# Two graph-attention layers: picks in another PSUM bank, lists ahead of the folds, the last turn's weights ahead of the rows, resident rows written by ScalarE

## The diff under test

Layer 0 alone is touched. The picks write to `ps_L` instead of `ps_X`, and TensorE no longer waits for a list before it transposes rows. VectorE does `bounded` ahead of `attended` and `listed_quad` ahead of both folds, ScalarE `reaches` and TensorE `picks` ahead of the rows. In the last quad, ScalarE's `exponentials` and `weights_turned` and TensorE's `prob_turned` and `sums` of the last turn stand ahead of the rows of the quad before. The normalized rows that layer 1 adds (`x1_all`) were copied by a transfer from `xn`; now ScalarE computes them a second time into place (`rows_kept`), and the store's semaphore counts 16 a quad instead of 32. SyncE's wait for `s_mean` is gone.

```diff
@@ -218,6 +218,7 @@
         s_xTc = sem("s_xTc")
         s_h = sem("s_h")
         s_hc = sem("s_hc")
+        s_x1 = sem("s_x1")
         s_st = sem("s_st")
         s_out = [sem(f"s_out{i}") for i in range(2)]
 
@@ -288,14 +289,12 @@
 
             def store(r, odd):
                 if at_least(r, 1):
-                    sp.wait_ge(s_st, r * 32)
+                    sp.wait_ge(s_st, r * 16)
                     apart(sp)
                 sp.wait_ge(s_hc, r + 1)
                 apart(sp)
                 sp.dma_start(table_quads[bass.ds(r, 1), :, :, :].rearrange("q i g d -> (q i) g d"),
                              hrow[0:G, odd, :, :]).then_inc(s_st, 16)
-                sp.dma_start(x1_all[0:G, bass.ds(r, 1), :, :].rearrange("i q g d -> i (q g) d"),
-                             xn[0:G, odd, :, :]).then_inc(s_st, 16)
 
             def step(q, odd):
                 if at_least(q, 2):
@@ -308,12 +307,11 @@
             for q in range(2):
                 load_turned(q, q)
                 load_rows(q, q)
-            sp.wait_ge(s_mean, 1)
             in_quads(sp, step)
             for r in range(NQ - 2, NQ):
                 store(r, r % 2)
 
-            sp.wait_ge(s_st, 32 * NQ)
+            sp.wait_ge(s_st, 16 * NQ)
             end = last_turn(sp)
             sp.wait_ge(s_mst, end * 16 + 32)
             apart(sp)
@@ -406,7 +404,7 @@
 
             in_quads(pool, gather_quad)
 
-            pool.wait_ge(s_st, 32 * NQ)
+            pool.wait_ge(s_st, 16 * NQ)
             end = last_turn(pool)
             with pool.Fori(0, pool.snap((end + 1) // 2)) as cc:
                 for h in range(2):
@@ -566,8 +564,6 @@
 
             def rows_normalized(layer, r, odd):
                 act.wait_ge(s_rstd[layer], r + 1)
-                if layer == 0 and at_least(r, 2):
-                    act.wait_ge(s_st, (r - 1) * 32)
                 if layer == 1 and at_least(r, 2):
                     act.wait_ge(s_out[odd], halved(act, r) * 16)
                 for g in range(Q):
@@ -586,7 +582,17 @@
                     nc.scalar.activation(xnT[:, :], ps_X[:, 0:Q * G], ACT.Copy, accum_out=xsum[:, bass.ds(r, 1)]
                                          ).then_inc(s_xTc, 1)
 
+            def rows_kept(r, odd):
+                for g in range(Q):
+                    last = nc.scalar.activation(x1_all[0:G, bass.ds(r, 1), g, :].rearrange("i o d -> i (o d)"),
+                                                y[0:G, odd, g, :], ACT.Identity,
+                                                scale=rstd[0:G, odd, g:g + 1], bias=shifts[0:G, odd, g:g + 1])
+                last.then_inc(s_x1, 1)
+
             def rows_out(r, odd):
+                if at_least(r, 2):
+                    act.wait_ge(s_st, moved(act, r, -1) * 16)
+                    apart(act)
                 act.wait_ge(s_h, r + 1)
                 for half, source in ((0, ps_X[0:G, 0:2 * WX]), (1, ps_T[0:G, 1, 0:2 * WX])):
                     hx = source.rearrange("i (g w) -> i g w", g=2)
@@ -607,14 +613,18 @@
                     locals_of(moved(act, q, 2))
                 if below(q, NQ - 1):
                     queries(moved(act, q, 1))
+                else:
+                    exponentials(hi)
+                    weights_turned(0, hi)
+                if below(q, NQ - 2):
+                    reaches(moved(act, q, 2))
                 if at_least(q, 1):
                     rows_normalized(0, moved(act, q, -1), 1 - odd)
                     rows_turned(moved(act, q, -1))
+                    rows_kept(moved(act, q, -1), 1 - odd)
                     rows_out(moved(act, q, -1), 1 - odd)
                 if below(q, NQ - 1):
                     sums_from_mean(0, moved(act, q, 1), 1 - odd)
-                if below(q, NQ - 2):
-                    reaches(moved(act, q, 2))
 
             locals_of(0)
             reaches(0)
@@ -626,11 +636,10 @@
             queries(0)
             in_quads(act, quad0)
             end = last_turn(act)
-            exponentials(end)
-            weights_turned(0, end)
             rows_normalized(0, NQ - 1, (NQ - 1) % 2)
             rows_turned(NQ - 1)
             rows_out(NQ - 1, (NQ - 1) % 2)
+            rows_kept(NQ - 1, (NQ - 1) % 2)
             act.wait_ge(s_mean, 2)
             nc.scalar.copy(mean1[:, 0:D], ps_X[:, 0:D]).then_inc(s_meanc, 1)
             act.wait_ge(s_meanc, 2)
@@ -676,7 +685,7 @@
                     rows_normalized(1, moved(act, q, -2), odd)
                     store_output(moved(act, q, -2), odd)
 
-            act.wait_ge(s_st, 32 * NQ)
+            act.wait_ge(s_st, 16 * NQ)
             differences(1)
             in_quads(act, quad1)
             weights_turned(1, end)
@@ -717,7 +726,7 @@
                     pe.wait_ge(s_picked, t)
                     for u in range(TILES):
                         k, g = u // Q, u % Q
-                        here = ps_X[:, 64 * u:64 * u + LOC]
+                        here = ps_L[:, 64 * u:64 * u + LOC]
                         nc.tensor.matmul(here, reached[:, g, k * P:(k + 1) * P], local[:, g, :], start=True, stop=False)
                         last = nc.tensor.matmul(here, ones_b[:, :], local[:, g, :], start=False, stop=True)
                     last.then_inc(s_pick, 1)
@@ -780,7 +789,6 @@
 
             def rows_turned(r, odd):
                 pe.wait_ge(s_xn[0], r + 1)
-                pe.wait_ge(s_list, moved(pe, r, 3) if below(r, NQ - 3) else NQ)
                 for g in range(Q):
                     last = nc.tensor.transpose(ps_X[:, g * G:(g + 1) * G], xn[0:G, odd, g, :], ident[0:G, 0:G])
                 last.then_inc(s_xT, 1)
@@ -805,12 +813,15 @@
                 pe.wait_ge(s_ptc[0], hi * 2 + 2)
                 if below(q, NQ - 1):
                     queries(moved(pe, q, 1), 1 - odd)
+                else:
+                    prob_turned(0, hi, last_one=True)
+                    sums(0, hi)
+                if more:
+                    picks(moved(pe, q, 2))
                 if at_least(q, 1):
                     rows_turned(moved(pe, q, -1), 1 - odd)
                     rows_out(moved(pe, q, -1))
                     pe.wait_ge(s_hc, q)
-                if more:
-                    picks(moved(pe, q, 2))
 
             locals_of(0)
             picks(0)
@@ -829,8 +840,6 @@
             queries(0, 0)
             in_quads(pe, quad0)
             end = last_turn(pe)
-            prob_turned(0, end, last_one=True)
-            sums(0, end)
             rows_turned(NQ - 1, (NQ - 1) % 2)
             rows_out(NQ - 1)
             pe.wait_ge(s_hc, NQ)
@@ -925,7 +934,7 @@
                     nc.vector.tensor_tensor(real[:, :, :], place[:, :, :], tot[:, :].unsqueeze(1).to_broadcast([P, K2, Q]),
                                             ALU.is_lt)
                     dve.wait_ge(s_pick, t + 1)
-                    pick = ps_X[:, :].rearrange("p (u w) -> p u w", u=TILES)
+                    pick = ps_L[:, :].rearrange("p (u w) -> p u w", u=TILES)
                     nc.vector.tensor_tensor(rank[:, :], place[:, :, :].rearrange("p k g -> p (k g)"),
                                             pick[:, :, C + 1:C + 2].rearrange("p u o -> p (u o)"), ALU.subtract)
                     dve.drain()
@@ -1064,17 +1073,15 @@
                 quad_turns(0, q, odd)
                 scans = below(q, NQ - 3)
                 j = moved(dve, q * 2, 6)
+                if below(q, NQ - 2):
+                    bounded(moved(dve, q, 2))
                 if at_least(q, 1):
                     attended(0, moved(dve, q, -1), 1 - odd)
-                if scans:
-                    fold(j, (2 * odd + 6) % (NS // 2), 0)
-                if below(q, NQ - 2):
-                    bounded(moved(dve, q, 2))
-                if scans:
-                    fold(moved(dve, j, 1), (2 * odd + 7) % (NS // 2), 1)
                 if below(q, NQ - 2):
                     listed_quad(moved(dve, q, 2))
                 if scans:
+                    fold(j, (2 * odd + 6) % (NS // 2), 0)
+                    fold(moved(dve, j, 1), (2 * odd + 7) % (NS // 2), 1)
                     counted()
 
             def finish(layer, end):
@@ -1103,7 +1110,7 @@
                 if at_least(q, 1):
                     attended(1, moved(dve, q, -1), 1 - odd)
 
-            dve.wait_ge(s_st, 32 * NQ)
+            dve.wait_ge(s_x1, NQ)
             in_quads(dve, quad1)
             finish(1, end)
```

## What the kernel has to compute

```python
# layer 0
scores = jnp.where(adj > 0, einsum('md,de,ne->mn', x, weight, input), NEG_PAD)
x1 = layernorm(x + softmax(scores / 0.07, axis=1) @ input)
# layer 1
h = x1 @ W
e = leaky_relu((h @ a1)[:, None] + (h @ a2)[None, :])
out = layernorm(x1 + softmax(where(adj > 0, e, NEG_INF), axis=1) @ h)
```

## Baseline

| what | value |
| --- | --- |
| time, median of 3 runs | 852.93 us (849.34 to 853.04) |
| the profiled execution's own time | 847.31 us |
| its span | 845.5 us |
| busy, share of the span | VectorE 59%, GpSimd 52%, PE 38%, ScalarE 37% |
| transfers of the software queue (loads, gathers) | 99.46 MB, 56.9% of 16 engines' span |
| copy `x_all<-xn` | 14 transfers of 220.0 KB |
| layer 0 | from the start to about 600 us |

### One profiled run, no edit

One profiled execution on the slowest core, in us unless ns is written; L12 is line 12 of the kernel. 1 busy time (PEld: TensorE's weight loads), 2 busy tenths in 40 slices (PEclk: granted clock), 3 DMA queues, 4 the chain that ended last, 5 costly groups with the idle time before them and its releaser, 6 DMA issues.

```text
span 845.5 us, 11676 instructions
## 1 busy us (share of the span) xinstructions
PE 322.5 (38%) x1866; PEld 279.1 (33%) x1867; DVE 499.5 (59%) x1427; ACT 315.7 (37%) x850; POOL 441.0 (52%) x475
## 2 busy tenths in 40 slices
PE   0034053252443524435244254344053444435422
PEld 0033043252333414425244244333053443334422
DVE  4565627858667686785866862332036556556564
ACT  0011033233342433423334235222066566466563
POOL 3007356766657575576665844500465544545543
PEclk9997565665656656566565665665567555565565
DMA  9999999999989999999999522200322222222265
GB/s 264 216 222 220 227 233 212 220 216 227 220 193 226 210 221 221 215 218 217 232 219 210 125 57 62 68 15 23 89 66 49 71 65 62 61 64 67 63 59 57
DMA packets 47356, 126.41 MB, mean 150 GB/s; under 512 B 8088, under 2 KB 32840, under 8 KB 40012
## 3 DMA queue, kind: packets, MB, share of 16 engines
q0 software_dynamic: 19328, 99.46, 56.9%
q1 hardware_dynamic: 19362, 19.68, 8.1%
q10 hardware_dynamic: 8618, 6.76, 2.7%
HBM read 190.03 MB, written 9.96 MB: 237 GB/s over the span
## 4 chain that ended last, share of the span: by engine, by line
DVE 22%; issue 20%; POOL 17%; DMA 13%; PE 9%; DVEq 9%; ACT 6%; ACTq 3%; POOLq 1%; SPq 0%
POOL st_mask L387 6%; POOL st_rows L378 6%; DVE scan_buf L890 6%; DMA scan_buf<-in_adjT 4%; DMA st_rows<-in_feat,idx_f 4%; POOL st_rows L422 4%; DMA st_mask<-in_adjT,idx_m 3%; PE ps_S L775 3%; DVE tmax L959 2%; ACT scan_buf L520 2%; PE ps_T L742 2%; DMA st_rows<-table,idx_h 2%; DVEq L891 2%; DVE y L1033 2%; DVE stats L1038 1%
## 5 line engine op out<-in xcount | busy, mean ns | idle before, releaser
L387 POOL DMA_INDIRECT st_mask<-in_adjT,idx_m x112 | 166.2, 1484 | 41.3 <-issue 29.9
L890 DVE TENSOR_TENSOR scan_buf<-scan_buf 128x5488 bf16<-128x5488 bf16 (+2 forms) x84 | 153.3, 1825 | 26.0 <-DMA scan_buf<-in_adjT 21.5
L422 POOL DMA_INDIRECT st_rows<-table,idx_h x128 | 121.6, 950 | 49.2 <-issue 36.2
L378 POOL DMA_INDIRECT st_rows<-in_feat,idx_f x112 | 110.2, 984 | 41.6 <-issue 29.9
L959 DVE TENSOR_REDUCE tmax<-ps_S 110x4 f32<-110x1024 f32 x28 | 34.3, 1225 | 147.5 <-PE ps_S L776 104.9
L342 POOL DMA_DIRECT2D scan_buf<-in_adjT x56 | 31.5, 584 | 109.6 <-issue 55.8
L574 ACT ACTIVATE xn<-y,shifts,rstd 110x128 f32<-110x128 f32 x112 | 46.3, 490 | 106.9 <-DVE shifts L1059 106.9
L754 PE MATMUL ps_O<-V,probT 128*110 x480 | 77.9, 329 | 21.4 <-ACT probT L529 21.2
L754 PEld LDWEIGHTS ps_O<-V,probT 128*110 128x110 f32 x480 | 71.7, 220 | 26.4 <-issue 26.4
L845 PE MATMUL ps_S<-ident,scan_buf 128*110 128x128 f32 x120 | 29.3, 426 | 115.8 <-ACT scan_buf L652 115.8
L742 PE MATMUL ps_T<-ident,prob 110*128 110x110 f32 x240 | 51.0, 393 | 42.8 <-ACT prob L505 41.2
(11 more groups left out here) (144 smaller groups left out, 783.7 us busy)
## 6 DMA issues: line engine op xcount, KB each, us to landing
scan_buf<-in_adjT POOLq DMA_DIRECT2D x56, 1347.5 KB, 17.3
masks<-fill ACTq DMA_DIRECT2D x16, 220.0 KB, 11.3
fill<-masks SPq DMA_DIRECT2D x16, 220.0 KB, 2.5
x_all<-in_feat SPq DMA_DIRECT2D x1, 3136.0 KB, 15.0
table<-hrow SPq DMA_DIRECT2D x14, 223.4 KB
xT_sb<-in_xT SPq DMA_DIRECT2D x14, 220.0 KB, 7.3
xres<-in_x SPq DMA_DIRECT2D x14, 220.0 KB
x_all<-xn SPq DMA_DIRECT2D x14, 220.0 KB
```

Of the source, the lines that this page charges most:

```text
L378: pool.indirect_dma_start(out=st_rows[:, 0, u, 0:D], out_offset=None, in_=feat, in_offset=bass.IndirectOffsetOnAxis(idx_f[:, u:u + 1].bitc ...
L387: pool.indirect_dma_start(out=st_mask[:, u, :], out_offset=None, in_=adjT, in_offset=bass.IndirectOffsetOnAxis(idx_m[:, u:u + 1].bitcast(U ...
L422: pool.indirect_dma_start(out=st_rows[:, 1 - h, u, :], out_offset=None, in_=table, in_offset=bass.IndirectOffsetOnAxis(idx_h[:, h, u:u + 1 ...
L890: nc.vector.tensor_tensor(units[:, :, 0:keep], units[:, :, 0:keep], units[:, :, w - keep:w], ALU.max)
```

## Timing with the edit

New time over old: 0.9589, so faster.

The changed kernel takes 816.36 us (median of four runs, 813.75 to 820.37), the kernel before 852.16 us beside it: ratio 0.9589, 95% interval 0.9543 to 0.9636, or 35.8 us less. The two profiled executions lie only 26.9 us apart (847.31 and 820.37 us: a quick one of before, the slowest of after), so the traces account for about 27 us and the remaining 9 us lie in executions that left no trace. By "the maxima" of a quad I mean VectorE's first instruction on its scores, `tmax`.

The account below looks back on a forecast made before the run. The prediction took the transfer engines to bound layer 0 during the loads; 10 (copy) + 10 (behind the loads) + 12 (last turn) + 1 (end wait) = 33 us, 853 to 820 us, range 798 to 836 in 8 cases of 10.

Parts of the forecast that it names:

- The transfer engines bound layer 0 while the adjacency is loaded: Layer 0 during loads: transfer share 1.02 in 35.30 us a quad, so the early list and free bank buy little.
- Behind the loads, two quads of about 5 us: Layer 0 after the loads: nothing hides the list any more, so two quads gain about 5 us each, 10 us.
- The removed copy gives 1 us a quad and 1 us at the end, 11 us: Layer 0's row copy, 220 KB a quad: 10 us over some ten quads, plus 1 us of VectorE's wait at the end.
- ScalarE's four extra activations: Layer 0, ScalarE: they fit into the 2.2 us for which it waits for TensorE's products, so they cost nothing.
- The last turn's weights ahead of the rows, 12 us: End of layer 0: exponentials ahead of the rows let the last merge begin near 568 instead of 580.59; 12 us counted.
- Load buffers come free later and the stream may run dry: Layer 0's loads, counter-case: buffers free some 3.5 us later a quad; 35 us lost against 23 won, about 865 us; slower: 0.04.

## Review

### Why the time came out as predicted, though the step on the transfers failed

The forecast was 820 us, 33 us less; measured were 816.36, 35.8 less. **The main cause is two changes of order: the list ahead of the folds, together with the picks' own bank, is worth 17.2 us by itself, the last turn ahead of the older rows 12.5 us.** The copy taken from the transfers adds 5.4 us, each of the three measured alone in the kernel before.

- **"The transfer engines bound layer 0 while the adjacency is loaded": wrong, and the step that failed.** The early list was therefore given nothing in some ten quads; alone, with its bank, it shortened ordinary ones from 34.1 to 36.5 us each to 31.6 to 33.5 without a byte less. The whole change takes 32.13 us for an ordinary quad at a share of 1.02 of the transfer engines; with half the loads it kept 32.13 us at 0.53, and with half the folding it fell to 30.90 at 1.03. A share near 1 says that packets are under way all the time, not that the work waits for them. The Trainium skill (Perfetto Trace Analysis, Identifying the Most-Contended Engine) judges transfers by HBM utilization instead of occupancy, as 16 engines make occupancy misleading; here too the share misled, with 32.13 us at 1.02 and at 0.53. Transfers do count elsewhere: half the loads brought the first scores 17.4 us sooner and took 14.5 us out of the next ten quads, most of it from the long ones. The kernel before was not run with fewer loads.
- **What did bound it** is a chain over two quads, which the kernel before shows in VectorE's timeline:

```profile
465.08 1.23 DVE L959 TENSOR_REDUCE tmax<-ps_S 110x4 f32<-110x1024 f32 x1 [5.00 <-PE ps_S L776]
...
493.51 0.17 DVE L949 TENSOR_SCALAR grow<-grow 128x8 f32<-128x8 f32 x1
...
499.18 1.22 DVE L959 TENSOR_REDUCE tmax<-ps_S 110x4 f32<-110x1024 f32 x1 [4.54 <-PE ps_S L776]
```

From the maxima at 465.08 to the list at 493.51 it is 28.4 us. The list before it was written at 458.95, its gathers followed, and their scores were taken at 499.18, 40.2 us later. Together 68.7 us for two quads, 34.3 each. Two such stretches add up to two periods whatever sets them; that they are one chain is seen at its joints, where GpSimd stood for 5.70 us until the list was done and VectorE for 4.54 us until the scores were, and in the shorter quads of the kernel with the early list alone. The change brings the list to 15.4 us behind the maxima (391.41 to 406.77); VectorE's own work then sets 32.1 us (25.8 us of instructions with short pauses between them), so only 2 to 3 us of GpSimd's former 5.7 us of standing were to be had per quad, and GpSimd now stands 7.1 us for a fold without harm.
- **"Behind the loads, two quads of about 5 us": mis-sized.** The last three quads gave 2.3 us with the lists alone, 3.6 in the whole change. The 5 us were GpSimd's whole idle time before a gather (5.70 us). But the gather also waits for TensorE's transposes, which in the kernel before ended at 457.23 us (455.26 + 1.97), while GpSimd began at 460.87, so at most 3.6 us hung on the list. With the list early, GpSimd still stands as long behind the loads, now for the transposes; timeline of the kernel after:

```profile
509.41 0.19 POOL L372 COPY idx_f<-lists 128x8 int32 x1 [7.11 <-PE ps_T L774]
```

The first of the three quads still folds and came to VectorE's 32.2 us, from 34.1. In the other two, without folds, VectorE waits 14.1 and 18.0 us for scores; they went from 30.9 to 29.1 and stayed at 27.9.
- **"The removed copy gives 1 us a quad and 1 us at the end, 11 us": mis-sized.** It gave 5.4 us. Its trace shows 2.0 at the end, where the first gather waits for one transfer instead of two, and no gain over the quads with loads (346.2 us against 345.2); some 3 us are not located. ScalarE's four extra activations cost nothing that shows, as was forecast.
- **"The last turn's weights ahead of the rows, 12 us": right, 12.5 us.** In the whole change the last merge began 7.9 us behind the running maxima instead of 20.5, VectorE's wait for the last sums fell from 13.35 to 0.76 us, and the older rows ran beside the last normalization.
- **"Load buffers come free later and the stream may run dry": did not happen** in net, though GpSimd's loads do wait for the folds now. A different loss came: single quads are longer, up to 40.4 us, and in the longest TensorE waits 12.30 us for the rows that feed the next queries.

So it is partly luck that the sum held: 7.7 us too much were credited behind the loads and 5.6 to the copy, against some 15 us from the list in the quads with loads, which were put at nothing (17.2 less 2.3; the two traces, which lie only 9.3 us apart, show 7.8 of it).

### What to carry to other kernels

Before a stretch is called bound by transfers, compare it with one that has none of them: if its period hardly changes, a chain of waits or one engine's own work sets it. Follow such a chain until it comes back to the same instruction, over two stages if need be, and divide; the gain of a shortened chain ends where the next engine's own work begins. An engine's idle time is not what the removal of one wait gives back, if a second condition is met hardly sooner. At the end of a stage, work for the last item belongs ahead of work for the item before it, if both are ready and only the first is on the chain.

### What was unexpected of the hardware

A small transfer suffers from a stream that does no harm to the period of most quads. The turned rows of a quad, 220 KB by SyncE's queue, landed a median of 6.6 us after issue before and 33.2 us after the change (transfers issued from 160 to 450 us); with the bank and the early lists alone it was 32.4, and 10.1 in the whole change with half the loads. So the new order and the full stream bring it about together; how the loads, which are issued earlier now, hold these transfers up is not shown. TensorE's timeline of the kernel after shows one of the waits:

```profile
332.57 1.84 PE L736 MATMUL ps_T<-xT_sb,w_sb 128*128 128x440 f32 x2 [12.30 <-DMA xT_sb<-in_xT]
```

The quad that holds it took 40.4 us instead of 32.1. In the traces such waits came in the middle of the loads and were gone in the last quads with loads; why they end there was not tried.
